# VectorE finishes the third shared group's activation blocks before it adds the first gathered expert rows

### Which function is being tuned?

```python
x = x + _L0_xattn_ref(_layernorm(x, axis=-1), ctx_4096, ctx_4096)
x2 = _layernorm(x)                                   # 2048 x 512
g_s, u_s = jnp.split(x2 @ shared_w_gate_up.T, 2, axis=-1)
shared_out = (silu(g_s) * u_s) @ shared_w_down.T     # the shared expert
topk_vals, topk_idx = jax.lax.top_k(softmax(x2 @ gate_w.T), 2)
topk_vals = topk_vals / jnp.sum(topk_vals, axis=-1, keepdims=True)
...
moe_out = jnp.einsum('eth,te->th', out_e, combine)   # two chosen experts of 16 per token
x = x + moe_out + shared_out
```

### What does the change do?

Only the order of VectorE's program behind the experts changes: the same 32 additions, the same other instructions. The first seven additions, which stood behind the second, third and fourth activation block of group 2, stand behind all of them and ahead of the low halves of the last group's tokens; those that follow are dealt out one place further back, with the last group's blocks followed by 4, 4, 5 and 5 additions instead of 4, 4, 4 and 5.

```diff
             for m in range(1, SB):
                 shared_multiply(2, m)
                 split_act_lo(2, m)
-                add_results(*((0, 0), (0, 2), (2, 5), (5, 7))[m])
+            add_results(0, 7)
             split_tokens_lo(3)
-            add_results(7, 11)
             shared_add(2, 0)
             shared_add(2, 1)
-            add_results(11, 14)
+            add_results(7, 11)
             shared_add(2, 2)
             shared_add(2, 3)
-            add_results(14, 15)
+            add_results(11, 14)
             for m in range(SB):
                 shared_multiply(3, m)
                 split_act_lo(3, m)
-                add_results(*((15, 19), (19, 23), (23, 27), (27, CHOICES * PAIRS))[m])
+                add_results(*((14, 18), (18, 22), (22, 27), (27, CHOICES * PAIRS))[m])
             dve.wait_ge(y_added, PAIRS)
```

### Where does the old version spend its time?

How to read it: one execution, slowest core, us unless ns; L and a number is a source line. 1 busy time by engine, 2 the same in 40 slices (tenths; PEclk the granted TensorE clock), 3 DMA queues, 4 the chain that set the end, 5 groups by cost and what they waited for, 6 DMA issues and landing times.

```text
span 471.4 us, 8677 instructions
## 1 busy us (share of the span) xinstructions
PE 448.6 (95%) x2412; PEld 322.2 (68%) x2412; DVE 282.5 (60%) x920; ACT 229.9 (49%) x551; POOL 253.8 (54%) x328
## 2 busy tenths in 40 slices
PE   8999999999999999889999999899889999979997
PEld 3545555554555454435888799799789999858885
DVE  3689997888789763387523644344333444149674
ACT  5467766667767643643023355454445656312220
POOL 2456665565556435607777198778567400077740
PEclk9899999999999988999999999999999999989999
DMA  6355555555553221115995778889777642268962
GB/s 218 92 198 181 174 184 157 157 183 204 178 170 118 106 74 40 70 48 185 344 356 203 272 265 273 312 298 315 262 255 257 215 162 96 90 192 274 293 223 89
DMA packets 41452, 91.74 MB, mean 195 GB/s; under 512 B 5056, under 2 KB 5184, under 8 KB 41408
## 3 DMA queue, kind: packets, MB, share of 16 engines
q1 hardware_dynamic: 33984, 61.83, 38.1%
q0 software_dynamic: 7424, 29.37, 18.8%
HBM read 49.76 MB, written 41.42 MB: 193 GB/s over the span
## 4 chain that ended last, share of the span: by engine, by line
PE 55%; DMA 13%; DVE 10%; ACT 8%; POOL 7%; issue 6%; DVEq 0%; ACTq 0%; POOLq 0%
PE bank L520 26%; DMA y_rows<-xg_sb 10%; PE bank L568 6%; POOL x_slots L1342 6%; ACT arena L860 3%; PE bank L532 3%; DVE bank L1055 3%; PE bank L744 3%; PE bank L646 2%; PE bank L644 2%; DVE arena L1014 2%; PE bank L667 2%; PE bank L540 2%; DMA x_slots<-spare,pos_i 2%; PE bank L578 2%
## 5 line engine op out<-in xcount | busy, mean ns | idle before, releaser
L520 PE MATMUL bank<-ring,xgT_hi 128*128 x376 | 69.6, 283 | 0.5 <-DVE xgT_lo L1123 0.5
L520 PEld LDWEIGHTS bank<-ring,xgT_hi 128*128 128x128 f32 x376 | 61.2, 190 | 4.7 <-issue 0.9
L520 PE MATMUL bank<-ring,xgT_lo 128*128 x188 | 53.2, 283 | 0.0
L1123 DVE TENSOR_TENSOR xgT_lo<-bank,xgT_hi 128x512 fp32r<-128x512 f32 x47 | 32.4, 691 | 28.8 <-ACT xgT_hi L922 25.3
L938 ACT COPY xg_sb<-bank 128x512 f32<-128x512 f32 x47 | 27.9, 594 | 33.2 <-DMA y_rows<-xg_sb 27.4
L1213 DVE TENSOR_TENSOR act_both<-bank,silu_sb 128x128 f32<-128x128 f32 x47 | 13.6, 290 | 48.7 <-ACT silu_sb L927 48.7
L520 PE MATMUL bank<-tokens_hi,shgu_hi 128*128 128x512 f32 x96 | 38.2, 398 | 2.8 <-DVE sh_act L1000 2.8
L1369 POOL DMA_INDIRECT x2T<-y_rows,pos_i x16 | 16.4, 1025 | 43.1 <-DMA y_rows<-xg_sb 38.5
L520 PE MATMUL bank<-tokens_hi,shgu_lo 128*128 128x512 f32 x96 | 37.9, 394 | 0.0
L520 PE MATMUL bank<-x2T_lo,shgu_hi 128*128 128x512 f32 x96 | 37.8, 394 | 0.0
L520 PEld LDWEIGHTS bank<-ring,xgT_lo 128*128 128x128 f32 x188 | 35.7, 190 | 0.0
(11 more groups left out here) (180 smaller groups left out, 1138.4 us busy)
## 6 DMA issues: line engine op xcount, KB each, us to landing
x_slots<-x2T SPq DMA_DIRECT2D x47, 256.0 KB, 3.3
y_rows<-xg_sb SPq DMA_DIRECT2D x47, 256.0 KB, 3.8
x2T<-x_slots SPq DMA_DIRECT2D x39, 256.0 KB, 4.4
x2T<-w_experts POOLq DMA_DIRECT2D x8, 768.0 KB, 6.2
spare<-w_experts POOLq DMA_DIRECT2D x8, 768.0 KB, 7.0
resid<-x SPq DMA_DIRECT2D x16, 256.0 KB, 2.8
arena<-ctx SPq DMA_DIRECT2D x16, 256.0 KB, 2.9
x_rows<-arena SPq DMA_DIRECT2D x16, 256.0 KB, 2.0
```

The lines of the kernel that those rows point to most:

```text
L520: last = mm(ps, a[i], b[k], start=start and n == 0, stop=stop and n == len(terms) - 1)
L1123: tt(dst, src, hi.bitcast(F32), ALU.subtract).then_inc(done, 1)
```

### How long did it take before?

| what | value |
|---|---|
| time, median of 3 runs (lowest to highest) | 466.98 us (465.71 to 470.55) |
| span of the profiled execution (its time without a profile is not recorded) | 471.4 us |
| PE busy | 448.6 us (95%) |
| DVE busy | 282.5 us (60%) |
| ACT busy | 229.9 us (49%) |
| POOL busy | 253.8 us (54%) |
| chain that ended last, by engine | PE 55%; DMA 13%; DVE 10%; ACT 8%; POOL 7%; issue 6% |
| 415 to 420 us: PE busy, DVE busy, DMA share | 2.32 us, 2.04 us, 0.72 |
| 420 to 425 us: granted clock of PE | 0.70 |

### What happened to the run time?

New time over old: 0.9922, so faster.

The changed kernel takes 463.97 us (median of 20 runs, 458.97 to 467.47); the kernel before, run beside it, 466.62 us (median of 20, 463.21 to 470.55). The ratio, with disturbed runs left out, is 0.9922 with a 95% interval of 0.9894 to 0.9949: faster by 0.8%, or 3.6 us with 2.4 to 4.9 us as the interval (0.0078, 0.0051 and 0.0106 of 466.62). The medians of all 20 runs are 2.65 us apart.

The account below looks back on a forecast made before the run. Behind the experts TensorE was taken to set the end, idle only in one gap. Removing the gap (2.95 us) and the lowered clock behind it (1.45 us) saves 4.4 us: forecast 462.7 us, range 461.2 to 464.4.

Parts of the forecast that it names:

- The main cause: Third block of group 2: VectorE's 4.96 us wait for gathered rows delays its multiplication; TensorE stands idle for 2.79 us.
- The sum of 4.4 us: TensorE's end behind the experts: 2.95 us from the gap plus 1.45 us from the lowered clock behind it.
- 2.95 us for the gap: Third block of group 2: multiplication runs at about 414.5, so TensorE goes on at 417.16 instead of 420.11.
- the clock term of 1.45 us: Seven matmuls behind the gap took 3.04 us at clock 0.70, against 1.59 at full pace; 1.45 us should go.
- What was put off: Before the last group's low halves: seven additions end at 427.3, token remainders near 429.8, needed at 430.8; 1 us left.
- The way to a slower time that the forecast named: Last group: fourth tile's gathers land some 5 us late, TensorE idles and loses its clock; about 469 us; slower: chance 0.03.

### Why was the prediction right, and where it was too sure?

The forecast was 462.7 us with a range of 461.2 to 464.4, and "within 1%" as the likeliest outcome (0.57); measured were 463.97 us and 0.8% faster. The forecast took 4.4 us off the 466.98 us of three runs, which is 462.6 rather than 462.7, and the measured time lies 0.4 us below the upper end of the range.

**The main cause, as forecast.** The forecast was that one multiplication of VectorE, for which TensorE waits, is held up by VectorE's wait for gathered rows. In the kernel before, VectorE stood 4.96 us in the wait for the first gathered rows, and the multiplication that frees TensorE's bank for its next up product stood behind it in VectorE's program. TensorE idled 2.79 us. With only the first two additions moved behind that multiplication, and everything else as before, the kernel took 0.9893 of the time before (0.9854 to 0.9932), as good as the whole change with 0.9922 (0.9894 to 0.9949); with all the rest of the change and only these two left in place it took 0.9984 (0.9946 to 1.0022), and TensorE had a gap of 2.68 us. It is the wait and not the work: with the order of before, but with the first six additions reading a buffer that is always there (so that three tiles lack their expert rows), the two ahead of the multiplication took 1.53 us, the multiplication came in time, and the time was 0.9872 (0.9821 to 0.9922). The Trainium skill, in "PSUM — Partial Sum Buffer", section "Engine vs sequencer instructions", calls the queues of ScalarE, VectorE and GpSimdE strictly first in, first out; the traces agree: while the wait for the gather lasted, nothing behind it ran, though the inputs of the multiplication had been ready since about 414.4 us by TensorE's pace.

**The sum of 4.4 us.** The forecast added 2.95 us for the gap and 1.45 us for the lowered clock behind it. Measured from the start of the first gather to the end, which leaves out the scatter of what runs earlier, the trace before shows 59.44 us and the trace after 54.99: 4.45 us. The part that comes of the gap was sized rightly: two executions with the gap but without the slower clock have tails of 58.00 and 57.79 us, 3.0 and 2.8 us above the changed kernel's.

**The step that was too sure: the clock term of 1.45 us.** The forecast counted the lowered clock behind the gap (0.70 in the trace) in full, as if every execution paid it. Both traces of the kernel before did (0.70 and 0.71, tails of 59.44 and 59.62 us). Two traces of a kernel that keeps the first two additions ahead of the multiplication and has the later ones in the new order, with gaps of 2.68 and 2.47 us, did not: 1.00, tails of 58.00 and 57.79 us. So the term is real where it occurs, 1.4 to 1.8 us between those tails, but it doesn't come with every gap of that length. The measured gain of 3.6 us (2.4 to 4.9; 2.65 between the medians) lies between 2.95 and 4.4 and fits either sum, so the measured time alone doesn't show that the clock term was sized rightly. The mean granted clock of the timed runs is 0.990 in the kernel before, 0.992 in the kernel that keeps the gap and 0.9935 with only the first two additions moved; one lowered stretch is worth 0.0036. That would fit a term that the kernel before pays in most runs, but the means don't say where in a run the clock was low. How often it is paid behind the gap, and whether that explains the 0.8 us that the gain lies below the forecast, stays open. The Trainium skill, in "TensorE: Matmul & The Clock Gate", section "HAM oscillation — how this bites in real kernels", describes a kernel whose TensorE waits some 3 to 5 us for data in each loop, is throttled again and starts its next burst cold. The waits here were shorter, 2.47 to 2.79 us, and two of the four traces show the slower clock behind them while two don't.

**What was put off.** The forecast had the seven moved additions start 10.2 us behind the first gather's start, the low halves of the last group's tokens end at 17.8, TensorE need them at 18.8, and the last addition end near 47. Measured: 10.24 (416.85 - 406.61), 17.8 (421.86 + 2.54 - 406.61), 18.81 and 47.6 (453.42 + 0.75 - 406.61). The additions needed no waiting at first, since the gathers had used the time to land. One step was missed: further on, VectorE waited 0.59 us for a gather, at 447.82, and the next multiplication came that much later. TensorE still had no gap in this trace. In the run with only two additions moved, which puts one addition more ahead of the last group's first multiplication, late gathers made VectorE wait 1.65 and 0.43 us there, and TensorE 0.27 us: the room at this place is small. The way to a slower time that the forecast named, gathers of the fourth tile landing 5 us late, did not occur: the seven additions followed each other without a wait.

### What carries over to other kernels?

An engine that works strictly in its program's order should run what the limiting engine waits for before it enters a wait for a transfer, even where the work behind that wait is short; what is put off needs a slot before its own reader, worked out in the trace. Compare traces from an event just ahead of the change, not by their spans: here 5.35 us of a difference of 9.8 us had nothing to do with it. And count a lowered clock behind a short gap as a term with a chance, not as a constant.

### What did the runs show of the hardware?

TensorE's clock fell to half (matmuls 0.43 us apart instead of 0.227) behind gaps of 2.79 and 2.63 us and stayed full behind gaps of 2.68 and 2.47 us; once it fell only 1.5 us after the engine had resumed work at full pace. The part ahead of the first gather, with the same program on TensorE and VectorE, ended between 405.71 and 412.87 us in eight traces, a spread of 7 us, wider than the effect under study; the two latest are the two with a lowered clock at 170 to 190 us.
